# Score products of two heads issued as a pair, alternating between the two 64-row halves of TensorE

## The diff under test

Scores of heads 2g and 2g+1 are issued together, alternating between the halves, and the eight steps become four groups. Within a group each engine goes through the parts of two heads in the order below; the side work of both steps follows, and the pieces of the previous batch are moved to other steps.

```diff
-    def pe_S(pe, b, par, h):
-        if h % 4 == 0:
-            ge(pe, f_act, NF * b + 6 + h // 4)
-        ge(pe, exp_done, n * b + h - 1)
-        lo, mt = DH0 * (h % 2), h // 2
+    def pe_S2(pe, b, par, g):
+        if g % 2 == 0:
+            ge(pe, f_act, NF * b + 6 + g // 2)
+        ge(pe, exp_done, n * b + 2 * g)
         for q in range(QT):
-            ins = pe.matmul(s_ps[h % 2][:, q * S:(q + 1) * S], qT[lo:lo + DH0, mt, q * P:(q + 1) * P],
-                            kT[lo:lo + DH0, par, mt, :], start=True, stop=True)
-        ins.then_inc(s_full, 1)
+            for h in range(2):
+                lo = DH0 * h
+                ins = pe.matmul(s_ps[h][:, q * S:(q + 1) * S], qT[lo:lo + DH0, g, q * P:(q + 1) * P],
+                                kT[lo:lo + DH0, par, g, :], start=True, stop=True)
+                if q == QT - 1:
+                    ins.then_inc(s_full, 1)
...
     def pe_turn(pe, b, par, front, heads, tail):
-        for s in range(n):
+        for g in range(n // 2):
             if heads:
-                pe_S(pe, b, par, s)
-            if s == 0 and tail:
-                pe_T(pe, b - 1, n - 1)
-            if s > 0 and heads:
-                pe_T(pe, b, s - 1)
-            if s < 2 and tail:
-                pe_PV(pe, b - 1, 1 - par, n + s - 2)
-            if s >= 2 and heads:
-                pe_PV(pe, b, par, s - 2)
-            pe_side(pe, s, b, par, front, tail)
+                pe_S2(pe, b, par, g)
+            for i in range(2):
+                if g == 0 and tail:
+                    pe_T(pe, b - 1, n - 2 + i)
+                if g > 0 and heads:
+                    pe_T(pe, b, 2 * g - 2 + i)
+                if g < 2 and tail:
+                    pe_PV(pe, b - 1, 1 - par, n - 4 + 2 * g + i)
+                if g >= 2 and heads:
+                    pe_PV(pe, b, par, 2 * g - 4 + i)
+            for i in range(2):
+                pe_side(pe, 2 * g + i, b, par, front, tail)
...
     def act_turn(act, b, par, front, heads, tail):
-        for s in range(n):
-            act_side(act, s, b, par, front, heads) if s < 5 else None
-            if s == 0 and tail:
-                act_C(act, b - 1, n - 1)
-            if s > 0 and heads:
-                act_C(act, b, s - 1)
-            if heads:
-                act_E(act, b, s)
-            act_side(act, s, b, par, front, heads) if s >= 5 else None
+        act_side(act, 0, b, par, front, heads)
+        for g in range(n // 2):
+            for i in range(2):
+                if g == 0 and tail:
+                    act_C(act, b - 1, n - 2 + i)
+                if g > 0 and heads:
+                    act_C(act, b, 2 * g - 2 + i)
+                if heads:
+                    act_E(act, b, 2 * g + i)
+            for s in (2 * g, 2 * g + 1):
+                if s > 0:
+                    act_side(act, s, b, par, front, heads)
...
     def dve_turn(dve, b, par, front, heads, tail):
-        for s in range(n):
+        for g in range(n // 2):
             if heads:
-                dve_M(dve, b, s)
-            if s % 2 == 0 and s < 4 and tail:
-                dve_F(dve, b - 1, 2 + s // 2)
-            if s % 2 == 0 and s >= 4 and heads:
-                dve_F(dve, b, s // 2 - 2)
-            if s == 0 and tail:
-                dve_R(dve, b - 1, n - 1)
-            if s > 0 and heads:
-                dve_R(dve, b, s - 1)
-            dve_side(dve, s, b, par, front, tail)
+                dve_M(dve, b, 2 * g)
+                dve_M(dve, b, 2 * g + 1)
+            for i in range(2):
+                if g == 0 and tail:
+                    dve_R(dve, b - 1, n - 2 + i)
+                if g > 0 and heads:
+                    dve_R(dve, b, 2 * g - 2 + i)
+            if g < 2 and tail:
+                dve_F(dve, b - 1, 2 + g)
+            if g >= 2 and heads:
+                dve_F(dve, b, g - 2)
+            dve_side(dve, 2 * g, b, par, front, tail)
+            dve_side(dve, 2 * g + 1, b, par, front, tail)
```

More of the change, by code:

```diff
@@ L304, in pe_side @@
             project(pe, f_ps[7 - s], wq, KD, 2 * (s - 6), xnT).then_inc(f_job, 1)
[L305 to L310, removed]
+        if tail and s in (1, 4):
+            i = s // 3
+            ge(pe, att_done, (n // 2) * t + 2 + 2 * i)
+            ge(pe, t_dve, NTL * t + i)
+            transposes(pe, t_ps, lambda k, q: att[:, q, (2 * i + k) * P:(2 * i + k + 1) * P]).then_inc(t_job, 1)
+        if tail and s in (6, 7):
+            if s == 6:
                 if isinstance(t, int) and t == 0:
@@ L313, in pe_side @@
                 ge(pe, t_dve, NTL * t + 2)
-            q = s - 4
+            q = s - 6
             for k in range(FT):
@@ L317, in pe_side @@
                                 start=(k == 0), stop=(k == FT - 1))
-            if s == 5:
+            if s == 7:
                 ins.then_inc(t_job, 1)
     def pe_turn(pe, b, par, front, heads, tail):
-        for s in range(n):
+        for g in range(n // 2):
             if heads:
-                pe_S(pe, b, par, s)
-            if s == 0 and tail:
-                pe_T(pe, b - 1, n - 1)
-            if s > 0 and heads:
-                pe_T(pe, b, s - 1)
-            if s < 2 and tail:
-                pe_PV(pe, b - 1, 1 - par, n + s - 2)
-            if s >= 2 and heads:
-                pe_PV(pe, b, par, s - 2)
-            pe_side(pe, s, b, par, front, tail)
+                pe_S2(pe, b, par, g)
[10 more added lines that the diff above has]
+                pe_side(pe, 2 * g + i, b, par, front, tail)
     def act_E(act, b, h):
@@ L419, in dve_side @@
                               v1[:, 1 - par, i * n:(i + 1) * n, 0:DH0], ALU.subtract).then_inc(f_dve, 1)
[L420 to L423, removed]
+        if tail and s in (2, 5):
+            i = s // 3
+            ge(dve, t_job, NTL * t + 1 + i)
+            dve.tensor_scalar(flat(attT[:, 2 * i:2 * i + 2, :]), t_ps[:, :], 1.0, None, ALU.mult).then_inc(t_dve, 1)
+        if tail and s == 7:
             ge(dve, t_job, NTL * t + 3)
```

## The program it belongs to

```python
def xattn(x, context, Wq, Wk, Wv, Wo, bo):   # x = layernorm(x)
    q = (x @ Wq).reshape(B, S, 8, 64).transpose(0, 2, 1, 3)
    k = (context @ Wk).reshape(B, L, 8, 64).transpose(0, 2, 1, 3)
    v = (context @ Wv).reshape(B, L, 8, 64).transpose(0, 2, 1, 3)
    attn = softmax(einsum('bhsd,bhld->bhsl', q, k) * 64 ** -0.5)
    out = einsum('bhsl,bhld->bhsd', attn, v)
    return out.transpose(0, 2, 1, 3).reshape(B, S, 512) @ Wo + bo
x = x + xattn(layernorm(x), ctx, ...)        # this stage: batch 8, S = L = 256
x = x + self_attention(layernorm(x)); x = x + top1_experts(layernorm(x))
x = x + xattn_one_head(layernorm(x), ctx, ...); x = x + shared_and_top3_experts(x)
```

## Where the time went without the edit

| | |
|---|---|
| measured time, median (lowest to highest) | 1274.84 us (1273.55 to 1276.59) |
| span of the profiled execution | 1278.5 us |
| busy TensorE / VectorE / ScalarE / GpSimd, whole span | 997.4 / 574.8 / 444.7 / 315.6 us |
| busy TensorE / VectorE / ScalarE, 150 to 180 us | 30.00 / 15.80 / 12.86 us |
| granted TensorE clock, 150 to 180 us | 1.00 |

### Its profile

The page is one execution under the profiler, slowest core; times in us unless marked ns, Lnnn a source line. Parts: engine busy times, 40 slices in busy tenths (PEclk is TensorE's granted clock), DMA queues, the critical chain, the costliest instruction groups (busy, mean ns, idle before and its releaser), DMA issues. The chain is left out here.

```text
span 1278.5 us, 22476 instructions
## 1 busy us (share of the span) xinstructions
PE 997.4 (78%) x7528; PEld 786.3 (61%) x7529; DVE 574.8 (45%) x1426; ACT 444.7 (35%) x994; POOL 315.6 (25%) x322
## 2 busy tenths in 40 slices
PE   7999999965898788993299999689978158888500
PEld 5777777744787677883166666578865046666400
DVE  2555555543787777783022222236553013333323
ACT  3444444423767676781121111023330012222100
POOL 2200000001455444463300000231106700000276
PEclk9999999996889889895599999889979579999855
DMA  7291120024333322213301110144102223333233
GB/s 231 79 346 44 40 105 0 1 107 113 88 88 89 88 64 85 66 52 144 117 25 33 33 33 25 54 140 134 56 1 80 105 71 98 98 98 98 83 117 121
DMA packets 81597, 110.30 MB, mean 86 GB/s; under 512 B 10433, under 2 KB 66769, under 8 KB 79345
## 3 DMA queue, kind: packets, MB, share of 16 engines
q1 hardware_dynamic: 72560, 81.32, 20.1%
q0 software_dynamic: 8960, 27.93, 6.6%
HBM read 67.01 MB, written 42.21 MB: 85 GB/s over the span
## 5 line engine op out<-in xcount | busy, mean ns | idle before, releaser
L1206 PE MATMUL bank<-w_all,r_all 128*128 x432 | 151.1, 482 | 1.9 <-ACT r_all L1238 1.9
L1225 PE MATMUL bank<-w_all,r_all 128*128 x616 | 147.0, 380 | 0.0
L710 ACT ACTIVATE r_all<-bank,r_all 128x256 f32<-128x256 f32 x256 | 108.7, 482 | 57.6 <-DVE r_all L761 55.9
L1232 ACT COPY r_all<-bank 128x256 f32<-128x256 f32 x85 | 31.6, 372 | 253.9 <-PE bank L1191 253.8
L1225 PEld LDWEIGHTS bank<-w_all,r_all 128*128 128x128 f32 x616 | 110.5, 190 | 12.0 <-issue 0.4
L1191 PE MATMUL bank<-ident,r_all 128*128 128x128 f32 x170 | 34.2, 284 | 97.1 <-issue 96.0
L1206 PEld LDWEIGHTS bank<-w_all,r_all 128*128 128x128 f32 x432 | 77.0, 194 | 41.5 <-issue 37.3
L1657 POOL DMA_INDIRECT w_all<-ys,slots x48 | 51.5, 1072 | 194.7 <-PEq L1644 180.4
L1250 DVE TENSOR_SCALAR r_all<-bank,r_all 128x128 f32<-128x128 f32 x124 | 37.8, 346 | 135.3 <-PE bank L1216 135.3
L608 PE MATMUL bank<-ident,r_all 128*128 128x128 f32 x512 | 91.3, 307 | 3.5 <-issue 2.9
L761 DVE TENSOR_REDUCE r_all<-bank 128x2 f32<-128x512 f32 x128 | 86.1, 681 | 15.0 <-PE bank L598 14.9
(11 more groups left out here) (184 smaller groups left out, 1858.5 us busy)
## 6 DMA issues: line engine op xcount, KB each, us to landing
w_all<-in_w SPq DMA_DIRECT2D x16, 1024.0 KB, 7.9
r_all<-zs SPq DMA_DIRECT2D x85, 128.0 KB, 2.0
ys<-r_all SPq DMA_DIRECT2D x85, 128.0 KB, 1.7
zs<-z_all POOLq DMA_DIRECT2D x4, 2048.0 KB, 21.8
w_all<-in_ew SPq DMA_DIRECT2D x12, 640.0 KB, 5.0
w_all<-k_parts SPq DMA_DIRECT2D x16, 384.0 KB, 4.2
q_parts<-w_all SPq DMA_DIRECT2D x24, 128.0 KB, 2.3
k_parts<-w_all SPq DMA_DIRECT2D x8, 384.0 KB, 2.6
```

What stands on the lines that cost most here:

```text
L710: ins = act.activation(p[:, h % 2, q, :], s_ps[h % 2][:, q * S:(q + 1) * S], ACT.Exp, bias=nmax[:, h % 2, q:q + 1])
L1206: ins = pe.matmul(h_ps[n][:, 0:HW], zT[:, p, k, :], w1[:, bass.ds(e * (KD * HID) + (k * HID + n * HW), HW)], start=(k == 0), stop=(k == KD ...
L1225: ins = pe.matmul(y_ps[p][:, 0:D], hT[:, p, i, :], w2[:, bass.ds(e * (MK * D) + i * D, D)], start=(i == 0), stop=(i == MK - 1))
```

## On the chip

The edit hardly moved the run time (+0.36%).

The kernel with paired scores takes 1279.97 us (median of 12 runs, 1275.76 to 1283.3), the kernel before, timed beside it, 1275.13 us (12 runs, 1271.36 to 1278.15). The ratio is 1.0036, 95% interval [1.0022, 1.005]: slower by 4.6 us.

The account below looks back on a forecast made before the run. The prediction took TensorE, busy all 30 us of the window in the first cross attention, as the bound. With 37 us added by waits and 27 us removed by overlapping scores, it forecast 1284 us, range 1266 to 1308.

Parts of the forecast that it names:

- TensorE bounds the stage: First cross attention: TensorE is busy all 30 us of the window at full clock, so changes to its stream count in full.
- The overlap would give back 27 us: Scores of two heads: five slots instead of eight, about 1.3 us instead of 2.12 us, returning 0.8 us for 32 pairs.
- alternation of halves: Paired scores: alternating halves lets the second instruction of one fp32 product run beside the first of the next.
- The second transposes of a pair wait for ScalarE's first copy: Between value products and second transposes: 1.3 us pass where TensorE went on after 0.50 us; 0.8 us in 31 pairs, 25 us.
- Other waits, 12 us: Third group's scores wait 0.8 us in 8 batches, 6 us; late key copies and the last batch add about 6 us.

## Looking back

### Why the prediction was right in direction and twice the size

**Slower was forecast (1284 us, 9 us more; its terms, 37 us added and 27 us given back, make 10 us), and 1279.97 us was measured, 4.6 us more by the ratio of 1.0036.** The cause: the scores of two heads ran side by side, which gave TensorE back 34 us, and the order in which the rest was issued made it wait as long again, above all for ScalarE's copy of the transposed weights, whose slot was still being read by value products issued ahead of the second transposes. With four slots for those copies, all orders kept, the kernel took 1256.78 us; with two slots but projections between the value products and the second transposes, and ScalarE's copies of those projections moved along, 1258.49 us. Both are some 20 us below the kernel before.

**TensorE bounds the stage, so what its stream gains or loses counts in full.** Right. It was busy in all 30 us of the window before; after the change it stood still for 3.18 us of the same window, and a batch in the middle of the stage took 32.7 us as before: the waits had eaten all that was given back.

**The overlap would give back 27 us.** This is the term that was mis-sized. The prediction let only one of a product's two instructions run beside the next product, so that a pair would cost five slots of eight, and 0.8 us in 32 pairs are 26 us, not the 27 us that it wrote. In the trace every instruction of a pair has its partner: eight take 1.06 us, four took 1.06 us before. That gives back 1.06 us in each of 32 pairs, 34 us, and the scores' busy time fell from 72.2 to 36.3 us. With the two heads' scores set apart by one transposes group the pair cost 2.12 us again, a batch rose by 4.65 us at full clock, and the kernel took 1325.37 us, some 9.6 us of it by a lower clock in its last batch.

**The reason given, alternation of halves, was wrong.** With four instructions of the even head issued before four of the odd head, the pair still took 1.07 us, and the kernel 1282.08 us (ratio 1.0048, interval 1.0032 to 1.0065, against 1.0036, 1.0022 to 1.005, with alternation: not told apart). Side by side in the queue was enough. The Trainium skill, "TensorE: Matmul & The Clock Gate", section "The mechanism", says that weight loads for another row group are pulled ahead while matmuls start and end in program order. The runs bear out the overlap of halves; but with heads in turn two matmuls are under way in the first 0.2 us, where program order would have the odd head's first stand behind three more of the even head. The measurement decides here.

**The second transposes of a pair wait for ScalarE's first copy: 0.8 us in 31 pairs, 25 us.** The mechanism was right, the size a little low: from the start of the value products before them 1.47 us pass where 0.49 us did, so 0.98 us, or 30 us in 31 pairs; the profile, which counts from modelled ends, has 26.1 us. The prediction had let the copy start with the products' last result after 0.66 us; it started after 0.74 us, and 0.15 us lie between its end and the transposes. Four slots took 0.54 us of most of these waits away (1.47 to 0.93 us).

**Other waits, 12 us: scores for the exponentials behind groups with little side work, the last batch, late key copies.** Behind the third group of a batch the scores wait 0.56 us for the exponentials (1.0 us in the first batch), not 0.8 us; the key copy costs 0.2 us once. The last batch, with no projections, waits 1.0, 1.56 and 1.0 us for exponentials besides the copies. In all that is 8.0 us of waits for exponentials.

**Where the 3.8 us of the stage arise.** The first write of the next stage moved from 280.9 to 284.7 us. The six batches in the middle are even: 32.73 us before (212.37 to 245.10), 32.70 us after (210.44 to 243.14). The last batch began 1.96 us earlier than before (243.14 against 245.10), thanks to the first batch, which took 24.84 us (22.20 to 47.04) instead of 26.79 us (21.87 to 48.66); its end, the last output projection, began 2.17 us later (275.60 against 273.43). So the last batch loses 4.1 us. The projection itself then took 5.41 us instead of 3.72 us, since the granted clock fell there: 0.72 from 275 to 281 us, against 1.00 in the stretch before. That adds 1.7 us which no term of the prediction had. Rows of the kernel before and, below it, of the kernel after (TensorE's busy time stands first, the clock third from the end):

```profile
273.00:277.20 4.20, 3.72 (x16) 2.96 (x16) 0.39 (x2) 0.00 (x0) 0.00 (x0) 1.00 0.00 0
```

```profile
265.00:275.00 10.00, 7.00 (x93) 6.06 (x91) 5.25 (x15) 1.78 (x4) 0.00 (x0) 1.00 0.00 1
275.00:281.00 6.00, 5.40 (x16) 4.14 (x16) 0.54 (x1) 0.00 (x0) 0.00 (x0) 0.72 0.01 3
```

The slowdown came out smaller than forecast because the gain was 7 us larger, while the waits summed to what was thought: the predicted 37 us added stand against some 36 us in the stage (34 us of gain and 3.8 us of loss, less 1.7 us of clock). That this sum fits is partly luck: the wait for the copy was 5 us larger than forecast, and the other waits, 8.2 us against 12 us, were 4 us smaller (added up one by one they make 38 us, and some 2 us of difference to the stage are not accounted for).

### What to carry to other kernels

Here the scores of 64 rows in opposite halves ran side by side when they stood together in TensorE's queue, and cost half; their order within the pair did not matter. But pairing one operation pairs all that hangs on it. Check each buffer that has a slot per head: if the instruction that frees the slot (here the value products) now stands in a queue just ahead of one that needs the slot's next filling signalled (here the second transposes), the engine waits for the whole filling. Give the buffer more slots, or put independent work between the two. Then look at the other engines' queues too: moving TensorE's projections alone gave 1277.41 us, moving ScalarE's copies with them 1258.49 us. Of these 19 us, 13.6 us were a wait for a key copy queued behind the exponentials, and some 6 us a lower clock in four batches.

### What the runs showed of the hardware

- Two fp32 products of 64 rows in different halves, written to different PSUM banks, overlap wholly: 8 instructions in 1.06 us, 4 in 1.06 us. The Trainium skill, "TensorEngine Tiling (Array Packing)", section "Theoretical Speedup", has up to 2 times for a dimension of 64; the trace agrees, 72.2 to 36.3 us.
- The even head's four instructions need not be finished first: issued ahead of the odd head's four, they still shared the time with them (1.07 us a pair, two under way in the first 0.2 us).
- The overlap went when full-height transposes stood between the two heads (1.06 us each), and was there in the one pair of that kernel that had none between (1.07 us for both).
- The granted clock was at half for most of a stretch from 282 to 312 us (mean 0.54) in the run with the two heads' scores set apart, behind a stretch in which TensorE was busy 7.18 of 9 us at full clock; what made it fall stays open, and it cost some 9.6 us there.
- With TensorE's projections moved and ScalarE's copies not, the clock fell in four of eight batches (mean 0.76 from 191 to 198 us, TensorE busy 5.39 of 7 us), and such a batch took 1.58 us more than one without. With the copies moved too it stayed at 1.00 through the eight batches.
